# Moving the w2 low parts from GpSimd to VectorE and reordering VectorE's steps in a fused attention and expert layer

### What does this kernel compute?

```python
def attn(x):                      # 16 heads of 16, window of 7, on layernormed x
    scores = einsum('bhld,bhlwd->bhlw', Q, Kw) / sqrt(16)
    attn = softmax(scores)        # over the 7 neighbours
    fw = attn * conn              # conn: softmax of a small MLP of the window position
    fw = fw / (fw.sum(-1, keepdims=True) + 1e-9)
    out = einsum('bhlw,bhlwd->bhld', fw, Vw)
    return out @ wo.T + bo

def ffn(x):                       # 8 experts, the best 2 of each token, on layernormed x
    raw_gate = softmax(x @ gate)
    gate_topk = renormalised top 2 of raw_gate
    h = relu(x @ W1[e] + b1[e]);  y_e = h @ W2[e] + b2[e]
    return sum of gate_topk * y_e

x = x + layernorm(attn(layernorm(x)))
x = x + layernorm(ffn(layernorm(x)))
```

### Which lines change?

The four subtractions of GpSimd's stage `low` are dropped there, and VectorE makes seven in the drain instead of three. In VectorE's list `multiply(0)` goes ahead of `stats2`; `residual`, `stats3` and `moments3` go ahead of most picks, so that more picks stand behind `sums`; `split_bias` runs one step later and at the end of the list.

```diff
@@ GpSimd
-            def low(u, k):
-
-                if k % 2 == 1 and not (isinstance(u, int) and u >= NU - 7):
-                    low_of(pool, nc.gpsimd, u)
-
             pool.wait_ge(s_cn, 15)
             run_steps(pool, NU, [(6, weigh_exp), (8, rstd3), (6, values), (7, rstd2),
-                                 (11, scatter), (14, low)], 4)
+                                 (11, scatter)], 4, NU)
             send(NU - 1, (NU // 2 + 1) % 2, 1)
             stage5_pool(pool)
@@ VectorE
             run_steps(v, NU, [
-                (8, stats2), (6, multiply(0)), (8, moments2), (8, split_bias), (6, multiply(1)),
-                (6, reduce_heads(0)), (11, pick(11)), (10, pick(0)), (6, reduce_heads(1)), (10, pick(1)),
-                (6, largest_score), (11, place(0)), (10, pick(2)), (6, lower), (11, place(1)),
-                (10, pick(3)), (8, residual), (11, place(2)), (10, pick(4)), (8, stats3),
-                (11, place(3)), (10, pick(5)), (8, moments3), (10, pick(6)), (6, sums),
-                (10, pick(7)), (6, denominator), (10, pick(8)), (6, invert), (10, pick(9)),
-                (10, pick(10)), (6, attention_weights)], 4)
+                (6, multiply(0)), (8, stats2), (8, moments2), (6, multiply(1)), (6, reduce_heads(0)),
+                (11, pick(11)), (6, reduce_heads(1)), (6, largest_score), (10, pick(0)), (6, lower),
+                (8, residual), (11, place(0)), (10, pick(1)), (8, stats3), (11, place(1)), (10, pick(2)),
+                (8, moments3), (11, place(2)), (10, pick(3)), (6, sums), (11, place(3)), (10, pick(4)),
+                (6, denominator), (10, pick(5)), (6, invert), (10, pick(6)), (10, pick(7)), (10, pick(8)),
+                (10, pick(9)), (10, pick(10)), (9, split_bias), (6, attention_weights)], 4)
@@ VectorE, the drain
             jop(V_.tensor_reduce(gz, le, AX.X, ALU.add))
-            for u in (NU - 7, NU - 5, NU - 3):
+            for u in range(1, NU - 1, 2):
                 low_of(v, nc.vector, u)
             stage4_dve(v, weights_of, lambda: low_of(v, nc.vector, NU - 1))
```

### What does the profiler show before the change?

The page is one execution under the profiler, slowest core; times in us unless marked ns, Lnnn a source line. Parts: engine busy times, 40 slices in busy tenths (PEclk is TensorE's granted clock), DMA queues, the critical chain, the costliest instruction groups (busy, mean ns, idle before and its releaser), DMA issues.

```text
span 666.5 us, 13527 instructions
## 1 busy us (share of the span) xinstructions
PE 532.9 (80%) x3870; PEld 495.9 (74%) x3871; DVE 467.6 (70%) x1058; ACT 330.5 (50%) x637; POOL 350.6 (53%) x374
## 2 busy tenths in 40 slices
PE   6996999999999958587402999999999999998000
PEld 2775888888888847576402999999999999998000
DVE  6559788888887878886463676666666666664493
ACT  1562344444444423131313776776767767663393
POOL 2204466567878888888872034343343433434294
PEclk9897999999999977687655999999999999999555
DMA  9336110111211111212165132232222222211793
GB/s 321 46 66 163 32 32 32 32 33 65 64 65 65 64 64 65 63 55 67 57 182 151 34 97 84 76 95 66 92 87 71 95 71 87 87 56 57 294 353 133
DMA packets 38811, 62.00 MB, mean 93 GB/s; under 512 B 9397, under 2 KB 27728, under 8 KB 38256
## 3 DMA queue, kind: packets, MB, share of 16 engines
q1 hardware_dynamic: 30144, 41.21, 20.9%
q0 software_dynamic: 6816, 18.69, 7.7%
q10 hardware_dynamic: 1808, 1.58, 0.9%
HBM read 33.10 MB, written 26.83 MB: 90 GB/s over the span
## 4 chain that ended last, share of the span: by engine, by line
PE 57%; POOL 17%; issue 9%; DVE 6%; ACT 5%; DMA 4%; SPq 1%; DVEq 0%; POOLq 0%; ACTq 0%
PE psC L1461 8%; POOL rows_in L850 6%; PE psC L687 6%; PE psC L688 6%; PE psC L692 6%; POOL wval L712 5%; PE psA L1434 5%; PE psA L668 3%; PE psA L669 3%; PE psA L670 3%; PE psB L669 3%; PE psB L668 3%; PE psB L670 3%; PE psT L637 3%; PE psC L1434 2%
## 5 line engine op out<-in xcount | busy, mean ns | idle before, releaser
L595 POOL DMA_INDIRECT rows_back<-ysb,xid x78 | 92.4, 1185 | 170.8 <-DVE xid L543 154.0
L1461 PE MATMUL psC<-con,wval 128*128 128x128 f32 x896 | 113.9, 293 | 4.9 <-POOL wval L712 4.9
L1461 PEld LDWEIGHTS psC<-con,wval 128*128 128x128 f32 x896 | 112.3, 209 | 5.1 <-issue 5.0
L712 POOL TENSOR_TENSOR wval<-fw,V 128x1792 f32<-128x1792 f32 x32 | 103.2, 3246 | 17.3 <-DVE fw L1041 16.1
L687 PE MATMUL psC<-w2l,hTh 128*128 x312 | 84.0, 302 | 0.0
L688 PE MATMUL psC<-w2h,hTh 128*128 x312 | 77.5, 282 | 0.0
L850 POOL DMA_INDIRECT rows_in<-Q,slots x64 | 63.6, 993 | 22.8 <-issue 22.5
L524 DVE TENSOR_TENSOR w1l<-w1r,w1h 128x1024 fp32r<-128x1024 f32 x39 | 47.8, 1225 | 30.1 <-issue 29.3
L989 DVE TENSOR_TENSOR prod<-psB,K 128x1792 f32<-128x1792 f32 x32 | 63.9, 2001 | 1.0 <-ACT psB L1328 0.9
L1001 DVE TENSOR_REDUCE raw<-prod 128x112 f32<-128x1792 f32 x32 | 63.8, 2008 | 0.0
L687 PEld LDWEIGHTS psC<-w2l,hTh 128*128 128x128 f32 x312 | 59.6, 191 | 0.0
(11 more groups left out here) (216 smaller groups left out, 1290.2 us busy)
## 6 DMA issues: line engine op xcount, KB each, us to landing
xg<-rows_in SPq DMA_DIRECT2D x39, 258.0 KB, 2.7
yp<-rows_back SPq DMA_DIRECT2D x16, 512.0 KB, 5.2
xs<-in_x SPq DMA_DIRECT2D x4, 1024.0 KB, 11.5
w1r<-in_w SPq DMA_DIRECT2D x8, 512.0 KB, 3.6
w2r<-in_w SPq DMA_DIRECT2D x8, 512.0 KB, 3.8
out_x<-fin SPq DMA_DIRECT2D x8, 512.0 KB, 3.2
rows_in<-fill SPq DMA_DIRECT2D x11, 258.0 KB, 5.1
rows_back<-ysb,xid POOLq DMA_INDIRECT x78, 2.4
```

What stands on the lines that cost most here:

```text
L595: nc.gpsimd.indirect_dma_start(rows_back, bass.IndirectOffsetOnAxis(ap=xid[:, k, b:b + 1], axis=0), ysb[:, k, b, :], None).then_inc(s_yst[ ...
L712: return on.tensor_tensor(wval[:, c, lo * D:hi * D].rearrange("p (a d) -> p a d", d=DH), fw[:, c, lo * H:hi * H].rearrange("p (a o) -> p a ...
L1461: mm = nc.tensor.matmul(psW[:, (i * C + c) * P:(i * C + c + 1) * P], wval[:, c, w * D + i * P:w * D + (i + 1) * P], ident, start=(w == 0), ...
```

### How fast was the old version?

| what | value |
|---|---|
| time, median of 3 | 669.14 us (668.74 to 669.49) |
| profiled execution | 668.41 us, span 666.5 us, mean granted TensorE clock 0.896 |
| busy over the span | PE 532.9, DVE 467.6, ACT 330.5, POOL 350.6 us |
| 100 to 200 us (100 us) | PE 96.5, DVE 85.3, POOL 70.6 us busy, granted clock 1.00 |
| 200 to 250 us (50 us) | PE 40.4, DVE 39.8, POOL 42.7 us busy, clock 0.93 |
| 250 to 310 us (60 us) | PE 43.1, DVE 49.8, POOL 50.2 us busy, clock 0.74 and 0.84 |
| 310 to 340 us (30 us) | PE 15.8, DVE 14.4, POOL 23.5 us busy, clock 0.67 |
| 380 to 600 us (220 us) | PE 220.0 us busy, clock 1.00 |

### What was predicted before the run?

GpSimd was taken to set the pace from about 200 us to the end of the scatter, TensorE before that. The terms 7.1 + 0.1 - 3.3 = 3.9 us saved gave 665.2 us, range 661.8 to 667.8.

### What happened to the run time?

Change in run time: -0.16%.

The changed kernel takes 668.46 us (median of 20 executions, 667.15 to 670.01) where the kernel before takes 669.48 us (median of 20). The ratio is 0.9984, with a 95% interval of 0.9976 to 0.9992: 1.0 us faster, a quarter of the 3.9 us that were forecast, and outside the forecast range. The profiled execution has a span of 666.6 us where before had 666.5, so the traces show where a gain was made and lost again. The profiled execution of before (668.41 us) lies 1.1 us under its median and that of the changed kernel (668.49 us) on its median; this is the 1.0 us that the medians show and the spans do not.

The account below looks back on a forecast made before the run.

Parts of the forecast that it names:

- the price of the subtractions on VectorE: In the drain, four subtractions cost VectorE 4.9 us, inside its 8.37 us wait for the first rows, so nothing.
- the subtractions lie on GpSimd's path: Between 212 and 317 us, on even pairs of steps, three subtractions of 2.37 us come off GpSimd's path: 7.1 us.
- the fourth is nearly worthless: The subtraction at 316.7 us hides behind TensorE, whose output product VectorE awaits until 319.17 us: about 0.1 us gained.
- the price of the picks: On odd steps, picks 4 to 6 behind GpSimd's weighting delay the weights: 1.1 us each, 3.3 us for three.
- the two parts simply add: In the GpSimd-bound stretch, subtraction gains and the reorder's cost sum directly: 7.1 + 0.1 - 3.3 = 3.9 us saved.
- to put the multiply ahead of the statistics: In VectorE's list, the product ahead of the statistics removes small TensorE waits, but where TensorE is full moves no end.

### Why was the prediction wrong?

**Main cause.** Moving four subtractions from GpSimd to VectorE's drain was booked as free, and it is not. They run there beside GpSimd's last row sends, which set when the expert stage can start: in eight kernels the time is the end of the last send plus 312.6 to 313.4 us. A send that begins during a subtraction with both operands in SBUF ends only 0.82 to 0.84 us after that subtraction; it takes up to 1.97 us in place of 0.96. The way from the last weighted values to the start of the last send grew from 51.0 to 53.4 us, which gave back 2.4 us of the 2.8 us won until then. With four of the seven subtractions held back until the sends had landed it was 51.5 us and the kernel took 665.9 us (0.9949 of before, against 0.9984 for the change). With one operand of those four in PSUM (so that these four low parts are not computed), and VectorE just as busy, the sends beside them took 0.96 us and the kernel 666.1 us (0.9940). The forecast time of 665.2 us is near what the change gives without most of this collision.

**The step that failed: the price of the subtractions on VectorE was put at nothing, because their 4.9 us fit into the 8.37 us for which it waited in the drain.** It was argued from the idle time of the engine that takes the work. That idle time was real: after the change VectorE still stood idle for 9.2 us before the first rows. What was not looked at is what GpSimd does in the same microseconds, and there the term that was put at nothing cost 2.4 us. The trace of before held the hint: one send took 1.47 us just where VectorE's first two subtractions stood, 347.05 to 349.4 us, among sends of 0.96 to 1.09.

**Right: the subtractions lie on GpSimd's path and the fourth is nearly worthless.** Forecast were 7.2 us off the path and 3.3 us for the longer chain of picks, 3.9 us together. The pipeline gained 303.58 - 300.76 = 2.8 us up to the last weighted values, and at the sixth send from the end it was 3.2 us ahead. About a microsecond is missing. One odd step more than the sum counted paid for the picks, 0.7 us (17.4 us up to the tenth weighted values, in place of 16.8), the three even steps gained 6.7 us in place of 7.1, and the last odd step lost 1.3 us and not 1.0. For the fourth subtraction, put at 0.1 us, there are 0.4 us at most (3.2 less 2.8).

**Right in size: the price of the picks.** Picks 4 to 6 moved behind the sums of the attention weights were put at 1.1 us for each odd step. The wait ahead of the weighted values grew from 1.2 to 2.2 us there, and the kernel before with nothing but the new order took 672.5 us, 3.3 us more than before on the same chip.

**Only half right: that the two parts simply add.** With the subtractions moved and the old order kept, the forecast's arithmetic would give about 7 us in the pipeline. The stretch from the tenth to the last weighted values gained 104.3 - 101.2 = 3.1 us and the kernel took 668.6 us. Once GpSimd is faster, the old list of VectorE, with the statistics of TensorE's output product ahead of the attention scores' multiply, waits for that product (18.5 us in all between 200 and 345 us, in place of 6.8). The forecast called it worth nothing to put the multiply ahead of the statistics. With the new list, multiply ahead, and only picks 4 to 6 back in front of the sums the kernel took 665.7 us (0.9931 of before). So the rest of the new list is worth about what its picks cost. How much of that is the multiply's place alone was not tried, as the two lists also differ in where the residual and its statistics stand.

**A small rest.** In the profiled execution TensorE began the expert stage 0.8 us earlier but reached the upper of its two clock levels (2.4 GHz) about 0.9 us later (from 367 to 368 us its granted clock was 0.62, where it was 1.00 before), so nothing was left. That was one execution of each, and the one of before was 1.1 us faster than its median; the medians differ by 1.0 us. What decides the moment of the rise was not tried.

The Trainium skill, "SBUF — State Buffer", section "Who interferes with whom", states that a VectorE instruction with two SBUF inputs contends with a GpSimd instruction that reads SBUF, because its second input comes through the read interface that the two engines share. The trace agrees: the slow sends, which take their row indices from SBUF, are those beside subtractions with two SBUF inputs, and beside subtractions with one operand in PSUM there was none. The same section infers that `tensor_tensor` leaves descriptor generation alone; for these indirect sends the measurement differs (0.96 to 1.97 us), and it decides.

### What carries over to other kernels?

Before moving work to an idle engine, look at what the others do in the same microseconds, above all at what GpSimd sends when VectorE's new work reads two tensors from SBUF; put such work behind the sends, or take one operand from PSUM. Work taken off the pacing engine is worth only the distance to the next limit, so price the two together and not one by one. And keep dependent small instructions out of the chain that the pacing engine waits for: here five of them in a row cost 1.0 us a step, while VectorE stood idle for 2.1 us just ahead of them.

### What did the runs show of the hardware?

- A row send of GpSimd (indirect DMA, indices in SBUF) takes 0.96 us alone or beside VectorE subtractions that read one operand from PSUM. One that begins during a 128x1024 float32 subtraction with both operands in SBUF ends 0.82 to 0.84 us after that subtraction does, so it takes up to 1.97 us; this holds for every send of the eight drains that began more than 0.2 us before such a subtraction ended. A subtraction that begins while a send is under way does not hold that send up (before, 352.18 us beside the send of 351.93: 0.96 us). The subtraction keeps its 1.22 us either way. Beside subtractions back to back, a send that has waited for one is followed by a send that begins 0.08 us after the start of a later one (348.36 against 348.28 us after), so three in a row take close to 2.0 us.
- The same meeting shows in the expert stage, where the sends back of the kernel before range from 0.955 to 1.873 us. There TensorE is never short of work and it costs nothing. GpSimd's and VectorE's timelines after; the sends end 0.82 and 0.83 us after the subtractions:

```profile
408.57 1.57 POOL L595 DMA_INDIRECT rows_back<-ysb,xid  x1 [0.30 <-issue]
415.05 1.83 POOL L595 DMA_INDIRECT rows_back<-ysb,xid  x1 [0.30 <-issue]
```

```profile
408.09 1.23 DVE L524 TENSOR_TENSOR w1l<-w1r,w1h 128x1024 fp32r<-128x1024 f32 x1 [0.90 <-issue]
414.82 1.23 DVE L524 TENSOR_TENSOR w1l<-w1r,w1h 128x1024 fp32r<-128x1024 f32 x1 [1.16 <-issue]
```

- Two executions of nearly equal kernels that start the expert stage 0.8 us apart reached full clock in the opposite order; differences of under a microsecond between single traces are not to be read.
